# Residual added by VectorE, outputs stored turned, eight GpSimd units, later q: a change to a fused metaformer block

### Which function is being tuned?

```python
# x: (16, 32, 16, 16) float32
x = x + conv(_ln_c(x), p2, p3, p4, w6, w7)       # layer norm over the 32 channels
t = to_tokens(x)
t = t + ffn(_ln_t(t), router_w, router_b, expert_w, expert_b)
x = from_tokens(t)

def conv(x, p2, p3, p4, w6, w7):
    t1 = stack([pad6(x)[:, :, 2*k:2*k+16, :] for k in range(7)])
    t3 = p3 * (p2 * t1)
    t5 = roll(p4 * x, 1, axis=3)                  # q in the kernel
    t6 = depthwise_conv(t5, w6, 3 rows, dilation 3)
    t7 = conv(x, w7, 1x7)
    t8 = einsum('ncs,nks->nck', x, t3) / sqrt(s)
    return einsum('nck,nks->ncs', t8, t7) / sqrt(c * 7) - t6

def ffn(x, ...):                                  # 8 experts, the best 2 chosen
    top_p, top_i = top_k(softmax(x @ router_w + router_b), 2)
    top_p = top_p / sum(top_p)
    out = einsum('bnd,edc->bnec', x, expert_w) + expert_b
    return sum of top_p times the chosen experts' out
```

### Which lines change?

The residual matmuls and the turning back are gone. VectorE adds `t1` in the copy out of PSUM, for all three regions, and packs 1 and 3 stay turned in `out_sb`; their stores are split into two each, six stores instead of three. GpSimd has eight units instead of seven, six of them ahead of the second half's gates. All of q on GpSimd waits for both halves of `z_tok`, and only the first of the row taps stands ahead of `m_turned(0)` on VectorE. The gates of half 0 are turned into bank 0, ahead of most expert products, and the orders on TensorE and ScalarE are as below. A second write of the second half's `rstd2` goes to PSUM.

```diff
-    POOL_UNITS = [2, 3, 4, 5, 6, 7, 8]
+    POOL_UNITS = [2, 3, 4, 5, 6, 7, 8, 9]
-        ps_gate = [bank[7], bank[7]]
+        ps_gate = [bank[0], bank[7]]
...
         def unit_slot(unit):
-            p, n = unit // QUADS, (unit % QUADS - turn(unit // QUADS)) % QUADS
+            p, n = unit // QUADS, unit % QUADS
...
# sync engine
             for k, g in enumerate(Y_ORDER):
-                p, n = Y_GROUPS[g]
-                if g == 0:
-                    sp.wait_ge(s_outsb, 1)
-                else:
-                    sp.wait_ge(s_outv, [o for o in Y_ORDER if o > 0].index(g) + 1)
-                sp.dma_start(out_v[:, p:p + n, :], out_sb[:, p:p + n, :]).then_inc(d_out, 16)
-            sp.wait_ge(d_out, 16 * len(Y_GROUPS))
+                p0, n = Y_GROUPS[g]
+                sp.wait_ge(s_outv, Y_ORDER.index(g) + 1)
+                for p in range(p0, p0 + n):
+                    back = turn(p) * C
+                    sp.dma_start(out_v[0:128 - back, p, :], out_sb[back:128, p, :]).then_inc(d_out, 16)
+                    if back:
+                        sp.dma_start(out_v[128 - back:128, p, :], out_sb[0:back, p, :]).then_inc(d_out, 16)
+            sp.wait_ge(d_out, 16 * (PACKS + HALVES))
...
# GpSimd
             for g in range(len(GROUPS)):
+                pool.wait_ge(s_zv, len(GROUPS))
                 pool.wait_ge(s_xn, g + 1)
-                if g == 1:
-                    pool.wait_ge(s_xt6, COLS6)
...
             gates(0)
-            for unit in POOL_UNITS[:5]:
+            for unit in POOL_UNITS[:6]:
                 gate_products(unit)
             gates(1)
-            for unit in POOL_UNITS[5:]:
+            for unit in POOL_UNITS[6:]:
                 gate_products(unit)
...
# ScalarE
+            gates_out(0)
             rstd_start2(1)
             for unit in POOL_UNITS[:4]:
                 product_copy(unit)
-            gates_out(0)
-            for unit in POOL_UNITS[4:6]:
+            second_weight(1)
+            for unit in POOL_UNITS[4:]:
                 product_copy(unit)
-            second_weight(1)
-            product_copy(POOL_UNITS[6])
             gates_out(1)
-            finish(0)
...
# VectorE
+                if h == 1:      # in deviations2
+                    dve.scalar_tensor_tensor(stat("r", h), w2[:, h, :], 1.5, stat("y", h),
+                                             ALU.subtract, ALU.mult).then_inc(s_rstd2, 1)
...
-                dve.tensor_tensor(stat("w", h), w1st[:, h, :], rstd2[:, h, :], ALU.mult).then_inc(s_w1r, 1)
+                dve.tensor_tensor(stat("w", h), w1st[:, h, :], stat("r", h), ALU.mult).then_inc(s_w1r, 1)
...
-                dve.tensor_copy(out_sb[:, p:p + n, :],
-                                ps_y[g][:, 0:n * S].rearrange("p (i s) -> p i s", s=S)).then_inc(s_outv, 1)
+                for q in range(p, p + n):
+                    wait_t1(dve, q)
+                dve.tensor_tensor(out_sb[:, p:p + n, :], ps_y[g][:, 0:n * S].rearrange("p (i s) -> p i s", s=S),
+                                  t1[:, p:p + n, :], ALU.add).then_inc(s_outv, 1)
...
-            rows(0)
+            row_step(0, 0)
             m_turned(0)
-            rows(1)
+            row_step(0, 1)
+            row_step(0, 2)
+            for step in range(COLS6):
+                row_step(1, step)
             gt_out(1)
...
             for g in Y_ORDER:
-                if g > 0:
-                    finish(g)
+                finish(g)
...
# TensorE
             small_products(3)
+            gates_turned(0)
             expert_products(0, range(2, QUADS))
-            residual_out(0)
-            residual_out(1)
+            bias(0)
             expert_products(1)
-            gates_turned(0)
-            bias(0)
-            residual_out(2)
+            expert_sum(0, 0)
             expert_products(2)
-            expert_sum(0, 0)
             expert_sum(0, 1)
-            expert_products(3)
+            expert_products(3, range(0, 2))
+            expert_products(3, range(2, QUADS))
             expert_sum(0, 2)
             expert_sum(0, 3)
             gates_turned(1)
-            residual_out(3)
             bias(1)
```

More of the change, by code:

```diff
@@ L196, in metaformer_block_kernel @@
         s_dtop, s_rdsmall, s_den, s_w1st = (sem(n) for n in ("s_dtop", "s_rdsmall", "s_den", "s_w1st"))
-        s_sr, s_sum, s_outsb, s_outv = (sem(n) for n in ("s_sr", "s_sum", "s_outsb", "s_outv"))
+        s_sr, s_sum, s_outv = (sem(n) for n in ("s_sr", "s_sum", "s_outv"))
         s_p = [sem(f"s_p{p}") for p in range(PACKS)]
@@ L233, in stat @@
             if h == 0:
-                return {"y": y2, "n": n2, "w": w1r}[name][:, h, :]
-            at = 4 * GB * E + "ynw".index(name) * GQ
+                return {"y": y2, "n": n2, "w": w1r, "r": rstd2}[name][:, h, :]
+            at = 4 * GB * E + "ynwr".index(name) * GQ
             return ps_route[:, at:at + GQ]
@@ L336, in bias_weights @@
                 pool.wait_ge(d_eb, 16)
-                pool.wait_ge(s_unit, 3)
+                pool.wait_ge(s_unit, 1)
                 pool.tensor_tensor(eb_unit[:, :, :, :].rearrange("p t n c -> p (t n) c"),
@@ L464, in _ @@
             weights_out()
[L465 to L469, removed]
             g_out(0)
@@ L566, in row_tap, with row_step @@
                 ins.then_inc(s_xt6, 1)
[L568 to L573, removed]
+            def row_step(h, step):
+                if step:
+                    dve.wait_ge(s_xt6, COLS6 * h + step)
+                row_tap(h, (1, 0, 2)[step])
             def tokens_scaled(g):
@@ L704, in scaled_weights @@
                 dve.wait_ge(s_w1st, h + 1)
-                dve.tensor_tensor(stat("w", h), w1st[:, h, :], rstd2[:, h, :], ALU.mult).then_inc(s_w1r, 1)
+                if h == 1:
+                    dve.wait_ge(s_rstd2, 2 * HALVES + 1)
+                dve.tensor_tensor(stat("w", h), w1st[:, h, :], stat("r", h), ALU.mult).then_inc(s_w1r, 1)
             def mixed(f):
@@ L727, in finish @@
                 dve.wait_ge(s_sum, SUM_ORDER.index(last_summed(g)) + 1)
-                dve.tensor_copy(out_sb[:, p:p + n, :],
-                                ps_y[g][:, 0:n * S].rearrange("p (i s) -> p i s", s=S)).then_inc(s_outv, 1)
+                for q in range(p, p + n):
+                    wait_t1(dve, q)
+                dve.tensor_tensor(out_sb[:, p:p + n, :], ps_y[g][:, 0:n * S].rearrange("p (i s) -> p i s", s=S),
+                                  t1[:, p:p + n, :], ALU.add).then_inc(s_outv, 1)
             dve.wait_ge(s_ident, 2)
[L733 to L736, removed]
+            dve.tensor_reduce(unit_of[:, :, :], ident[:, :].rearrange("p (t n e) -> p t n e", n=QUADS, e=E),
+                              AX.X, ALU.add).then_inc(s_unit, 1)
             to_tokens(0)
@@ L755, in _ @@
             to_channels(1)
-            rows(0)
+            dve.wait_ge(d_w6, 16)
+            row_step(0, 0)
             m_turned(0)
-            rows(1)
+            row_step(0, 1)
+            row_step(0, 2)
+            for step in range(COLS6):
+                row_step(1, step)
             gt_out(1)
@@ L901, in gates_turned @@
                 pe.wait_ge(s_gate, h + 1)
-                pe.wait_ge(s_rdsmall, PACKS)
-                if h == 1:
-                    pe.wait_ge(s_gtok, 1)
+                pe.wait_ge(s_rdsmall, (PH, PACKS)[h])
                 pe.transpose(ps_gate[h][:, 0:TOK], gate[:, h, :, :, :].rearrange("p t n e -> p (t n e)"),
@@ L934, in bias @@
                               gt_tok[:, h, :], start=first, stop=False)
[L936 to L942, removed]
             def expert_products(p, quads=range(QUADS)):
```

### Where does the old version spend its time?

How to read it: one execution, slowest core, us unless ns; L and a number is a source line. 1 busy time by engine, 2 the same in 40 slices (tenths; PEclk the granted TensorE clock), 3 DMA queues, 4 the chain that set the end, 5 groups by cost and what they waited for, 6 DMA issues and landing times.

```text
span 52.5 us, 1781 instructions
## 1 busy us (share of the span) xinstructions
PE 46.1 (88%) x710; PEld 36.0 (69%) x710; DVE 34.9 (67%) x119; ACT 16.5 (31%) x47; POOL 15.4 (29%) x43
## 2 busy tenths in 40 slices
PE   0899999994899999999959999995999999999900
PEld 0877299892587967499548585671959779799800
DVE  0304879979999089906599999899899759302030
ACT  4503472384300033055300353839904000500000
POOL 4770000088002980000000030089999800000000
PEclk9999999999999999999999999999999999999999
DMA  0666212222000000000000000000000000041202
GB/s 0 169 211 100 30 24 77 23 92 67 0 12 0 0 0 12 0 0 0 0 0 19 0 0 0 0 0 12 0 0 0 0 0 0 0 149 51 88 12 100
DMA packets 3492, 1.64 MB, mean 31 GB/s; under 512 B 2110, under 2 KB 3486, under 8 KB 3486
## 3 DMA queue, kind: packets, MB, share of 16 engines
q1 hardware_dynamic: 3486, 1.55, 11.1%
HBM read 1.02 MB, written 0.52 MB: 29 GB/s over the span
## 4 chain that ended last, share of the span: by engine, by line
PE 71%; DVE 15%; ACT 6%; issue 3%; POOL 1%; POOLq 0%; DVEq 0%; ACTq 0%
PE bank L976 14%; PE bank L870 11%; PE bank L961 10%; PE bank L803 7%; PE bank L820 5%; PE bank L895 5%; PE bank L933 4%; PE bank L941 4%; DVE xn_tok L533 4%; PE bank L850 3%; PE bank L984 3%; DVE z_tok L578 3%; PE bank L881 2%; ACT p_copy L456 2%; DVE xc_tok L508 1%
## 5 line engine op out<-in xcount | busy, mean ns | idle before, releaser
L357 POOL TENSOR_TENSOR gated<-p_copy,gater 128x512 f32<-128x512 f32 x7 | 7.1, 1048 | 2.9 <-ACT p_copy L456 2.9
L976 PE MATMUL bank<-ident,gated 128*128 128x128 f32 x64 | 7.6, 274 | 0.0
L976 PEld LDWEIGHTS bank<-ident,gated 128*128 128x128 f32 x64 | 7.0, 141 | 0.7 <-issue 0.7
L961 PE MATMUL bank<-we,t 32*128 32x256 f32 x64 | 7.1, 406 | 0.0
L870 PE MATMUL bank<-xn,m_t 32*32 32x240 f32 (+3 forms) x224 | 6.1, 353 | 0.5 <-DVE m_t L546 0.5
L722 DVE TENSOR_TENSOR gated<-bank,gater 128x512 f32<-128x512 f32 x9 | 5.7, 680 | 1.0 <-PE bank L961 1.0
L329 POOL TENSOR_TENSOR q_sb<-xn,p_sb 128x240 f32<-128x240 f32 x4 | 2.8, 703 | 10.8 <-DVE xn L540 7.1
L984 PEld LDWEIGHTS bank<-ident 128*128 128x128 f32 x24 | 4.0, 242 | 2.6 <-POOL ident L307 1.5
L820 PE MATMUL bank<-z_tok,xn_tok 32*32 32x224 f32 (+3 forms) x256 | 5.6, 310 | 0.2
L961 PEld LDWEIGHTS bank<-we,t 32*128 32x128 f32 x64 | 4.4, 183 | 2.0 <-issue 1.7
L870 PEld LDWEIGHTS bank<-xn,m_t 32*32 32x32 f32 x224 | 4.4, 103 | 1.6 <-DVE m_t L546 0.9
(11 more groups left out here) (106 smaller groups left out, 65.8 us busy)
## 6 DMA issues: line engine op xcount, KB each, us to landing
x_sb<-in_x_dram SPq DMA_DIRECT2D x2, 128.0 KB, 2.3
x_sb<-in_x_dram SPq DMA_DIRECT2D x1, 256.0 KB, 2.8
out_dram<-out_sb SPq DMA_DIRECT2D x1, 256.0 KB, 2.2
out_dram<-out_sb SPq DMA_DIRECT2D x2, 128.0 KB, 1.7
wr_sb<-in_L_ffn_expert_w_dram SPq DMA_DIRECT2D x4, 32.0 KB
p_sb<-in_L_conv_p_dram SPq DMA_DIRECT2D x1, 128.0 KB
w_sb<-in_L_conv_w_dram SPq DMA_DIRECT2D x1, 112.0 KB
w_sb<-in_L_conv_w_dram SPq DMA_DIRECT2D x1, 84.0 KB
```

Source lines behind the costliest of these rows:

```text
L357: pool.tensor_tensor(unit_slot(unit), p_copy[:, k, :, :, :], unit_gates(unit), ALU.mult).then_inc(s_srp, 1)
L961: ins = pe.matmul(product_bank(unit)[:, half * EC:(half + 1) * EC], t1[rows, p, half * TOK:(half + 1) * TOK], we[rows, :], start=True, sto ...
L976: ins = pe.matmul(ps_y[g][:, col:col + TOK], part.rearrange("p n c -> p (n c)"), ident[:, :], start=first, stop=(tile == last_summed(g) an ...
```

### How fast was the old version?

| | us |
|---|---|
| Median of 3 runs (lowest to highest) | 55.06 (54.88 to 56.39) |
| Profiled execution: time, span | 54.89, 52.5 |
| TensorE matmul busy | 46.1 (88%) |
| VectorE, ScalarE, GpSimd busy | 34.9, 16.5, 15.4 |
| Chain that ended last | PE 71%, DVE 15%, ACT 6% |
| `xn_tok` (L533), first and second half, 128x512 each | 0.69 and 1.14 |
| Last matmul ends, last store issued, span ends | 49.94, 50.4, 52.5 |
| Granted TensorE clock | 1.0 of full in the whole span |

### What was expected?

The prediction took TensorE to bound the kernel from 31.7 us to the last matmul, less waits put in by other engines. Sum: 55.06 - 1.8 - 0.13 + 0.35 = 53.5, taken as 53.4 us, range 52.6 to 54.6.

### What happened to the run time?

The kernel now needs 1.7% less time.

| | before | after |
|---|---|---|
| Median, us | 54.97 | 54.0 (53.94 to 54.14, 6 runs) |
| Ratio | | 0.9834, 95% interval 0.9804 to 0.9864 |
| Profiled execution: time, span | 54.89, 52.5 | 53.94, 51.3 |
| TensorE matmul busy | 46.1 | 44.1 |
| Last matmul ends | 49.94 | 48.49 |

The kernel is 0.97 us faster; 1.7 were forecast (55.06 to 53.4). The last matmul comes 1.45 us earlier, the store at the end gives back 0.25, and the span is 1.2 us shorter. An execution that takes over 1.5% longer than the fastest of its kernel counts as slow, and every ratio compares the others only.

A forecast was written before the change was run, and what follows sets the result against it.

The forecast's parts named there:

- three outcomes: Whole kernel: faster by over 2% (chance 0.70), within 2% (0.25), slower (0.05).
- the largest credit: TensorE after 31.7 us: of residual matmuls of 1.06, 0.43 and 0.43 us removed, 1.5 us are real gain.
- That TensorE's wait for the gates goes, and counts: TensorE, 35.54 to 36.83 us: the 1.29 us behind two product copies and the gates' copy goes.
- The wait of 0.8 us for GpSimd's unit 3: TensorE at expert_sum(0,0): it needs GpSimd's units 2 and 3, ready at 36.3, so about 0.8 us of waiting.
- The copy of unit 7: Third pack's products wait for this ScalarE copy, expected near 38.4, costing about 0.6 us more than an unhindered start.
- a walk through the new order: TensorE to its last matmul: ends near 48.1 instead of 49.94, a gain of 1.8 us.
- Early shift: Second half's normalisation takes about 0.7 us without q instead of 1.14, but only 0.13 us arrives on TensorE.
- The store: End of the kernel: the last pack needs two stores, and one issue adds 0.35 us.
- The way to slower: Row taps stretch beside q(1), t1 over a microsecond late, copies hold TensorE: 55.7 us or more; chance of slower 0.05.

### Why was the prediction right on the direction and too large on the gain?

The prediction was 53.4 us (52.6 to 54.6) against 55.06; measured 54.0 against 54.97. The direction and the range held. The gain was 0.97 us instead of 1.7. Of its three outcomes the prediction gave 0.70 to faster by over 2%; what came, 1.7% (1.4 to 2.0), is the one that it gave 0.25, within 2%. That the number was this close was in part luck: the largest credit, 1.5 us for the residual matmuls, was mostly not real, and most of what brought the gain, VectorE's earlier end, had no term in the sum.

**The main cause.** The kernel became faster because VectorE frees the PSUM bank of unit 11 at 40.21 us instead of 41.65, so that the last pack's expert products end at 41.45 instead of 42.90; everything behind them follows at the same distance, and the last matmul ends 1.45 us earlier. Here a unit is one image's expert product, a stage the four products of one pack, and unit 11's bank is the last of the four that the last pack needs. In every kernel run, the last pack's stage ends 1.24 to 1.25 us after that bank comes free, whatever TensorE did before:

| Kernel | unit 11's bank free | last pack's products end | difference |
|---|---|---|---|
| before | 41.65 | 42.90 | 1.25 |
| before, with only the gates early | 41.65 | 42.89 | 1.24 |
| changed, unit 9 back on VectorE | 41.04 | 42.28 | 1.24 |
| changed | 40.21 | 41.45 | 1.24 |
| changed, q early as before | 40.57 | 41.81 | 1.24 |
| changed, residual matmuls back on TensorE | 40.54 | 41.78 | 1.24 |
| before, without the residual matmuls | 42.74 | 43.98 | 1.24 |
| changed, first half's gates late | 42.77 | 44.01 | 1.24 |

The two kernels left out of the table, the last products in one piece and the scaled weights read from SBUF, give 1.24 to 1.25 too, at 40.2 to 40.3 us.

The 1.44 us have two parts. VectorE gates two units there instead of three: 1.29 us instead of 1.88, so 0.59; with unit 9 back on VectorE alone, the stage ended 0.55 us later. And VectorE starts on them at 38.92 instead of 39.77, 0.85 earlier. Of that, 0.25 is a shift of the whole kernel that is already there at VectorE's first gated product (31.31 instead of 31.56) and goes with the later q: with q alone as before, the time rose from 54.0 to 54.29.

The other 0.60 come from VectorE's own small steps. Its gates were ready at 38.62 instead of 39.77, so 0.90 earlier beyond the shift. ScalarE's second weight no longer stands behind two more product copies (VectorE's multiply by it starts at 37.36 instead of 37.89, half of which is the shift), and a small operation of VectorE, the scaled weights, took 0.17 us instead of 0.80. But 0.29 of the 0.90 were not used: VectorE then waited for unit 10's product, in the third pack's stage, whose own last bank came free with ScalarE's copy of unit 7 at 37.88. So in the changed kernel this copy sets VectorE's start. These parts weren't each run alone, and their split is read from the rows.

**That the removed residual matmuls are real time: wrong.** The prediction counted 1.5 us of TensorE's work as gain. With the residual put back on TensorE in the changed kernel, and three stores instead of six, the last matmul ended only 0.34 us later and the span was the same, 51.4 us. Its time was 54.0 us in three of ten executions (ratio 0.9833 against 0.9834) and 54.9 to 55.1 in seven, with the same span; that difference lies outside the span. Taking the residual matmuls out of the kernel before, with VectorE's add and the six stores but none of the new order, made it slower, 55.98 us (ratio 1.0183): they had filled a wait. Without them TensorE stood 0.59 and 0.69 us, then its granted clock fell from 2.4 to 1.2 GHz for the stretch up to 40.7 us, and the bias took 1.70 us instead of 1.16.

**That TensorE's wait for the gates goes, and counts: half right.** The 1.29 us before the bias (the turned gates times the expert biases) were gone, but in the kernel before they set nothing: with only the gates turned early, it took 54.92 us (ratio 0.9985), the last pack's products started 0.68 us earlier and took 0.67 us longer. In the new order the early gates matter, though. With only the gates and the bias put back late, the kernel took 56.49 us in one execution and 57.5 in three: the third pack's products started at 39.8 instead of 37.3, VectorE waited 2.85 us for them, and the clock fell to half again. How much the late gates cost at full clock wasn't measured.

**What is given back: the waits were seen, their price mis-sized.** The wait of 0.8 us for GpSimd's unit 3 was 0.6 (TensorE resumed at 36.24, forecast 36.3 before the early shift). The copy of unit 7 ended at 37.88, not near 38.4. But what follows a freed bank costs 1.24 us. The third pack's products and the last pack's took 1.81 and 1.30 us, 0.97 more than twice the 1.07 of an unhindered stage, where the prediction had 0.6 for the third pack and nothing for the last. For the last pack, whose bank came free at 40.21, this set the end directly.

The forecast's last matmul, near 48.1 (48.0 with the early 0.13), came at 48.49. The four terms that the prediction lists, 1.5 and 1.29 us taken away and 0.8 and 0.6 given back, make 1.4 and not the 1.8 that it used; the rest came from a walk through the new order that it doesn't itemise, so the miss can't be divided among the terms. The 1.4 would have given 48.5, but that too would have been luck, as the runs show two of its terms to be nearly worthless by themselves.

Why a freed bank costs 1.24 us is read from the program's order and these rows; no run changed that order. The matmuls of a pack are issued image by image in the first token half and then the second, and an image's matmuls all use the same 32 rows of the array. Eight matmuls on two images took 1.06 us and sixteen on four images 1.07, so images run beside each other, and one image's matmuls one after another. The image whose bank comes last still has all its own to do, 1.07 of the 1.24 us. The Trainium skill, "TensorE: Matmul & The Clock Gate", section "Part 3: Packing small matmuls — row/col tiling", says that tiles in different row groups run concurrently and that matmuls start and end strictly in program order. The trace agrees, by these 1.07 us, and so does the run with the last products in one piece instead of two: the stage took 1.30 us either way (54.02 us).

**Early shift: right in kind, 0.13 forecast, 0.24 arrived.** The prediction had the second half's normalisation faster without q beside it. The matmuls behind the second correlations started at 14.36 instead of 14.60. The second half's normalisation took 0.69 us instead of 1.14, and with q early again 1.13. The Trainium skill, "SBUF — State Buffer", section "Who interferes with whom", says that a VectorE instruction with two SBUF inputs contends with a GpSimd instruction that reads SBUF. The trace agrees, by these 0.45 us.

**The store: right in kind.** 0.35 us were forecast for the second store of the last pack, and the end of the span moved 0.25 us away from the last matmul. VectorE's add with `t1` took 0.42 us, as its copy did.

**The way to slower, VectorE's row taps stretched by q: didn't come.** The first row tap beside q took 1.19 us instead of 0.71, but all taps were done at 20.76 instead of 21.40, as they no longer waited for q in the second half. Slower did come in two of the trials, by another way that the prediction lacked: waits of TensorE and then half its clock.

**What stays open.** The span of the profiled execution fell by 1.2 us and its time by 0.95. The time exceeds the span by 2.4 us before, by 2.6 in the changed kernel, by 2.25 with unit 9 back on VectorE, and by 2.6 or by 3.5 to 3.7 in executions of one kernel, the changed one with the residual back on TensorE. None of the runs tells what sets this; it is 0.2 us of the missing gain.

### What carries over to other kernels?

When several small matmuls fill PSUM banks that other engines empty, look for the last bank to come free and add one image's chain of matmuls with its start, here 1.24 us; TensorE's work and waits ahead of that count for nothing unless they reach it. Work removed from an engine that is 88% busy is worth only what a run with that work alone put back shows: here 1.9 us of matmuls were worth 0.34 us at the last matmul, and nothing in the span, since one store less made up for it. Compare spans as well as times: that run's times alone, mostly 54.9 us, would have pointed the other way. Before taking filler work out of a stretch with waits, look at what the clock does: two waits of 0.6 to 0.7 us stood ahead of each fall to half that was traced here, and the kernel before, without the first of them, kept the full clock in its trace.

### What was not expected of the hardware?

A VectorE operation on 128x16 elements, reading two SBUF operands, took 0.80 us in the kernel before (from 38.60), 0.97 with only the gates early (from 38.42) and 0.80 without the residual matmuls (from 38.77). Each time it came inside one of GpSimd's products of 1.05 us and ended 0.03 to 0.04 us after it, at 39.40, 39.39 and 39.57. In the changed kernel without the copy in PSUM it came at 38.02, just before the end of such a product at 38.14, and took 0.17 us. So 0.6 us earlier on VectorE brought 0.6 us more.

With one of the two operands in PSUM it didn't wait for a product. In the changed kernel with the residual back on TensorE it came well inside one and took 0.17 us; VectorE, then GpSimd:

```profile
38.02 0.17 DVE L697 TENSOR_TENSOR bank<-w1st,bank 128x16 f32<-128x16 f32 x1
```
```profile
37.46 1.05 POOL L354 TENSOR_TENSOR gated<-p_copy,gater 128x512 f32<-128x512 f32 x1
```

In the changed kernel itself the operation comes near the end of a product, so the copy in PSUM brought nothing there (53.99 us without it).

TensorE's granted clock fell to half, 1.2 GHz, in both kernels in which TensorE had stood 0.58 to 0.59 and 0.69 us at this place, and that cost the bias 0.44 to 0.54 us and the sums or products behind it about 0.9 us more. In the traces of the kernel before, with the residual matmuls in the first of the two waits, and of the changed kernel the clock stayed at 2.4 GHz or within 1% of it in the mean. That the two waits bring the fall about isn't shown, and the residual matmuls don't always prevent it: of 37 executions of the kernel before, three took 56.35 to 56.39 us, and the two of them whose clock is on record have a mean of 0.97 and a span of 54.0, as in the trace without the residual matmuls (0.97 and 53.9). The Trainium skill, "TensorE: Matmul & The Clock Gate", section "Part 1: The HAM clock gate", describes a gate between 1.2 and 2.4 GHz that follows the array's activity; the two traces agree with both levels.
